# Gated block: powers ahead of GpSimd's divisions, gate and up products as three products of rounded parts

**Profile.** The page is one execution under the profiler, slowest core; times in us unless marked ns, Lnnn a source line. Parts: engine busy times, 40 slices in busy tenths (PEclk is TensorE's granted clock), DMA queues, the critical chain, the costliest instruction groups (busy, mean ns, idle before and its releaser), DMA issues. The chain is left out here.

```text
span 1427.6 us, 34694 instructions
## 1 busy us (share of the span) xinstructions
PE 1265.9 (89%) x12166; PEld 1058.4 (74%) x12166; DVE 964.3 (68%) x1987; ACT 760.1 (53%) x1371; POOL 672.8 (47%) x602
## 2 busy tenths in 40 slices
PE   5799999999999688459996899999999997766787
PEld 3688888888887467358874788888888886555455
DVE  5577777777777565456406677777777776565995
ACT  2577777777776211012143677777777775123111
POOL 2556656656654223044232566566566653324341
PEclk9999999999999885569998899999999999868998
DMA  6677776776774220625537577767767762100000
GB/s 198 175 203 188 182 195 177 184 203 177 186 171 103 47 48 3 208 63 182 181 111 227 165 192 181 194 177 186 200 178 185 199 149 66 35 1 3 0 12 19
DMA packets 106724, 198.31 MB, mean 139 GB/s; under 512 B 43662, under 2 KB 63791, under 8 KB 106641
## 3 DMA queue, kind: packets, MB, share of 16 engines
q1 hardware_dynamic: 105104, 193.32, 51.3%
q0 software_dynamic: 1536, 3.88, 0.9%
HBM read 88.26 MB, written 10.62 MB: 69 GB/s over the span
## 5 line engine op out<-in xcount | busy, mean ns | idle before, releaser
L844 POOL TENSOR_SCALAR cross_prob<-cross_prob,cross_inverse 128x1024 f32<-128x1024 f32 x256 | 288.7, 1128 | 348.3 <-DVE cross_inverse L593 348.3
L771 ACT ACTIVATE cross_prob<-cross_negated,cross_negmax 128x1024 f32<-128x1024 f32 x256 | 294.9, 1152 | 148.7 <-DVE cross_negmax L585 148.4
L585 DVE CUSTOM_DVE_ANT_0 cross_negated<-cross_scores,cross_bias 128x1024 f32<-128x1024 f32 x256 | 313.6, 1225 | 31.1 <-PE cross_scores L476 13.7
L489 PE MATMUL cross_turn<-ident,cross_prob 128*128 128x128 f32 x2048 | 270.9, 275 | 14.9 <-POOL cross_prob L844 11.8
L489 PEld LDWEIGHTS cross_turn<-ident,cross_prob 128*128 128x128 f32 x2048 | 240.9, 142 | 54.7 <-POOL cross_prob L844 15.8
L780 ACT COPY cross_probT<-cross_turn 128x512 f32<-128x512 f32 x256 | 149.6, 584 | 68.7 <-PE cross_turn L489 67.6
L476 PE MATMUL cross_scores<-cross_keys,cross_qbd 96*128 96x512 f32 x512 | 169.9, 414 | 12.6 <-POOL cross_qbd L836 12.6
L601 DVE COPY cross_probT<-cross_turn 128x512 f32<-128x512 f32 x256 | 175.6, 686 | 5.5 <-PE cross_turn L489 5.5
L824 POOL TENSOR_TENSOR cross_ctx_lo<-cross_raw,cross_ctx_hi 128x512 fp32r<-128x512 f32 x120 | 156.0, 1302 | 24.6 <-ACT cross_ctx_hi L747 24.6
L419 PE MATMUL cross_out<-cross_wv_hi,cross_ctx_lo 128*128 128x256 f32 x488 | 147.9, 303 | 0.0
L421 PE MATMUL cross_out<-cross_wv_hi,cross_ctx_hi 128*128 128x256 f32 x488 | 137.7, 282 | 0.0
(11 more groups left out here) (269 smaller groups left out, 2061.4 us busy)
## 6 DMA issues: line engine op xcount, KB each, us to landing
cross_keys<-cross_key_hi SPq DMA_DIRECT2D x512, 128.0 KB, 2.3
cross_raw<-in_ctxT SPq DMA_DIRECT2D x32, 1024.0 KB, 5.6
cross_keys<-cross_key_lo SPq DMA_DIRECT2D x256, 128.0 KB, 2.4
cross_bias<-bias_rows SPq DMA_DIRECT2D x32, 512.0 KB, 3.6
up_sb<-in_moe_w SPq DMA_DIRECT2D x8, 1024.0 KB, 9.8
down_sb<-in_moe_w SPq DMA_DIRECT2D x8, 1024.0 KB, 11.6
cross_stacked_q<-q_rows SPq DMA_DIRECT2D x90, 64.0 KB, 2.0
q_rows<-cross_negated SPq DMA_DIRECT2D x8, 256.0 KB, 2.4
```

The costliest lines, as they stand in the source:

```text
L489: last = pe.transpose(ps_t[part][:, k * P:(k + 1) * P], prob[n % 2][:, kt * P:(kt + 1) * P], ident)
L585: dve.tensor_tensor_reduce(negated[n % 2], ps_s[n % 2][:, :], bias_sb[par][:, :], -1.0, 3.0e38, ALU.add, ALU.min, negmax[:, n % 2:n % 2 + ...
L771: act.activation(prob[n % 2][:, :], negated[n % 2], ACT.Exp, bias=negmax[:, n % 2:n % 2 + 1], scale=-1.0, accum_out=total[:, n % 2:n % 2 + ...
L844: pool.tensor_scalar(prob[n % 2][:, :], prob[n % 2][:, :], inverse[:, n % 2:n % 2 + 1], 1.0, ALU.mult, ALU.mult).then_inc(prob_ready, 1)
```

**Old kernel.**

| what | us |
|---|---|
| time before, median of 3 runs (1421.0 to 1427.67) | 1421.72 |
| the profiled execution's own time | 1429.85 |
| its span | 1427.6 |
| rotation stage (second) | about 1240 to 1262 |
| gated block, first product to last addition | 1315.1 to 1425.5 |
| PE / DVE / POOL busy, 1370 to 1380 | 10.0 / 9.62 / 3.95 |
| PE / DVE / POOL busy, 1380 to 1390 | 9.32 / 9.66 / 3.78 |
| PE / DVE / POOL busy, 1410 to 1420 | 9.06 / 1.88 / 0.00 |
| granted clock 1320-1330, 1360-1370, 1400-1410, 1410-1420 | 0.69, 0.83, 0.79, 0.53 |
| 12 down products of a tile, at 1400.45, 1406.79, 1414.95, 1421.95 | 2.95, 5.75, 5.26, 3.05 |
| DVE: first operations (L1676) of the last two roundings | 0.52, 1.60 |

**Reference program.**

```python
def _L1_attn_ref(x, w_qkv, w_proj, b_proj):
    ...
    q = _apply_rope(q, cos, sin)
    k = _apply_rope(k, cos, sin)
    ...
    return out @ w_proj + b_proj

def _L1_ffn_ref(x, w_gate, w_up, w_down):
    def fp4_quant_dequant(x):      # blocks of 16 along the last dimension
        scale = jnp.max(jnp.abs(xb), axis=-1, keepdims=True) / 6.0
        scale = jnp.maximum(scale, jnp.float32(1e-12))
        xn = xb / scale
        idx = jnp.searchsorted(_MID, jnp.abs(xn))
        q = _GRID[idx] * jnp.sign(xn) * scale
        return q.reshape(shape)
    gate = fp4_linear(x, w_gate)   # fp4_linear quantizes both sides
    y = fp4_linear(x, w_up)
    h = jax.nn.silu(gate) * y
    return fp4_linear(h, w_down)
...
x = x + _L1_attn_ref(_layernorm(x, axis=-1), L1_attn_w_qkv, L1_attn_w_proj, L1_attn_b_proj)
x = x + _L1_ffn_ref(_layernorm(x, axis=-1), L1_ffn_w_gate, L1_ffn_w_up, L1_ffn_w_down)
```

**Change tried.** The rounding's two power operations become `powers`, after which GpSimd's next division may start (`powered`). Token pairs are divided and multiplied back on VectorE, no longer on GpSimd. Turned tokens are kept as a rounded part (`xq_hi`, ScalarE) and the remainder (`xq_lo`, VectorE), the gate and up weights likewise; each product becomes three. The weights are parted in `rope_block` by ScalarE and GpSimd, and the projection's bias is added to `x` there by GpSimd instead of in `gated_block`. The order of the lists changes: turned tokens and joins move. (What is left out of the diff are names, buffers and semaphores.)

```diff
@@ -947,6 +951,14 @@
             if b_row is None:
                 for parity in range(2):
                     pool.memset(value[parity][:, :, :], 0.0).then_inc(cleared, 1)
+            if residual is not None:
+                x, row = residual
+                for i in range(NT):
+                    pool.tensor_tensor(x[:, i, :], x[:, i, :], row, ALU.add)
+            if split is not None:
+                for i in range(NT):
+                    pool.wait_ge(split_hi, i + 1)
+                    pool.tensor_tensor(part(lo, i), part(whole, i), part(hi, i).bitcast(F32), ALU.subtract)
 
         @block.tensor
         def _(pe):
@@ -989,6 +1001,8 @@
                         act.copy(own(value[parity][:, i, :]), own(ps_v[i % 2][:, :])).then_inc(v_copied, 1)
                 if i:
                     copy_turn(i - 1)
+                if split is not None:
+                    act.copy(part(hi, i), part(whole, i)).then_inc(split_hi, 1)
             copy_turn(NT - 1)
 
         @block.vector
...
@@ -1670,11 +1684,15 @@
         n = n or self.width
         return eng.tensor_tensor(self.by_block(self.v[:, 0:n]), self.by_block(x), self.wide(self.inverse, slice(0, n // HD)), ALU.mult)
 
+    def powers(self, dve, c, power, n=None):
+        n = n or self.width
+        v, power = self.v[:, 0:n], power[:, 0:n]
+        c.link(dve.tensor_scalar(power.bitcast(U32), v.bitcast(U32), self.EXPONENT, None, ALU.bitwise_and))
+        return dve.tensor_scalar(power, power, 1.0, self.LAST_PLACE, ALU.max, ALU.mult)
+
     def round(self, dve, c, power, total, n=None):
         n = n or self.width
         v, power, total = self.v[:, 0:n], power[:, 0:n], total[:, 0:n]
-        c.link(dve.tensor_scalar(power.bitcast(U32), v.bitcast(U32), self.EXPONENT, None, ALU.bitwise_and))
-        c.link(dve.tensor_scalar(power, power, 1.0, self.LAST_PLACE, ALU.max, ALU.mult))
         c.link(dve.tensor_tensor(total, v, power, ALU.add))
         return dve.tensor_tensor(v, total, power, ALU.subtract)
...
@@ -1751,9 +1767,10 @@
                         if i:
                             pe.wait_ge(done, 2 * i - 1 + c)
                         for k in range(G):
-                            last = pe.matmul(banks[c][:, :], xqT[:, k, i * P:(i + 1) * P],
-                                             gate_upT[:, k, at + c * HW:at + (c + 1) * HW],
-                                             start=(k == 0), stop=(k == G - 1))
+                            rows, columns = slice(i * P, (i + 1) * P), slice(at + c * HW, at + (c + 1) * HW)
+                            pe.matmul(banks[c][:, :], xq_lo[:, k, rows], gate_up_hi[:, k, columns], start=(k == 0), stop=False)
+                            pe.matmul(banks[c][:, :], xq_hi[:, k, rows], gate_up_lo[:, k, columns], start=False, stop=False)
+                            last = pe.matmul(banks[c][:, :], xq_hi[:, k, rows], gate_up_hi[:, k, columns], start=False, stop=(k == G - 1))
                         last.then_inc(what, 1)
 
             def turn(i):
@@ -1782,20 +1799,20 @@
                 project(i)
             turn_tokens(0)
             gate_up(0)
+            turn_tokens(1)
             project(4)
             project(5)
-            turn_tokens(1)
             gate_up(1)
+            turn_tokens(2)
             project(6)
             project(7)
-            turn_tokens(2)
             for i in range(2, NT):
                 gate_up(i)
+                if i in (3, 5):
+                    turn_tokens(group_of[i] + 1)
                 turn(i - 2)
                 if i >= 3:
                     down(i - 3)
-                if i in (3, 5):
-                    turn_tokens(group_of[i] + 1)
             down(NT - 3)
             turn(NT - 2)
             down(NT - 2)
@@ -1822,7 +1839,7 @@
             def copy_tokens(k):
                 a, b = groups[k]
                 act.wait_ge(tokens_turned, k + 1)
-                act.copy(xqT[:, :, a * P:b * P], ps_x[:, :, 0:(b - a) * P]).then_inc(tokens_copied, 1)
+                act.copy(xq_hi[:, :, a * P:b * P], ps_x[:, :, 0:(b - a) * P]).then_inc(tokens_rounded, 1)
 
             copy_tokens(0)
             silu(0)
@@ -1831,9 +1848,9 @@
             copy_tokens(2)
             for i in range(2, NT):
                 silu(i)
-                copy_turn(i - 2)
                 if i in (3, 5):
                     copy_tokens(group_of[i] + 1)
+                copy_turn(i - 2)
             copy_turn(NT - 2)
             copy_turn(NT - 1)
 
...
@@ -1864,24 +1880,25 @@
                 part = xn[:, i, :]
                 c.link(tq.scales(dve, c, part, D))
                 c.link(tq.divide(dve, part, D))
+                c.link(tq.powers(dve, c, tpower, D))
                 c.link(tq.round(dve, c, tpower, ttotal, D))
-                tq.multiply(dve, part, D).then_inc(tokens_quantized_v, 1)
-
-            def token_scales(k):
+                tq.multiply(dve, part, D).then_inc(tokens_quantized, 1)
+
+            def quantize_pair(k):
                 c.wait()
-                if k == 2:
-                    dve.wait_ge(tokens_quantized_v, 2)
-                else:
-                    dve.wait_ge(tokens_quantized_p, k - 2)
-                tq.scales(dve, c, flat(xn[:, groups[k][0]:groups[k][1], :])).then_inc(tokens_scaled, 1)
-
-            def token_round(k):
-                dve.wait_ge(tokens_divided, k - 1)
-                if k == 2:
-                    dve.wait_ge(tokens_quantized_v, 2)
-                else:
-                    dve.wait_ge(tokens_rounded, k - 2)
-                tq.round(dve, c, tpower, ttotal).then_inc(tokens_rounded, 1)
+                dve.wait_ge(tokens_quantized, k)
+                part = flat(xn[:, groups[k][0]:groups[k][1], :])
+                c.link(tq.scales(dve, c, part))
+                c.link(tq.divide(dve, part))
+                c.link(tq.powers(dve, c, tpower))
+                c.link(tq.round(dve, c, tpower, ttotal))
+                tq.multiply(dve, part).then_inc(tokens_quantized, 1)
+
+            def rest_of_tokens(k):
+                a, b = groups[k]
+                dve.wait_ge(tokens_rounded, k + 1)
+                dve.tensor_tensor(xq_lo[:, :, a * P:b * P], ps_x[:, :, 0:(b - a) * P], xq_hi[:, :, a * P:b * P].bitcast(F32),
+                                  ALU.subtract).then_inc(tokens_copied, 1)
 
             def multiply(i):
                 for h in range(2):
@@ -1900,6 +1917,8 @@
                 dve.wait_ge(divided, i + 1)
                 if i:
                     dve.wait_ge(rounded, i)
+                q[i % 2].powers(dve, c, power).then_inc(powered, 1)
+                dve.wait_ge(powered, i + 1)
                 q[i % 2].round(dve, c, power, total).then_inc(rounded, 1)
 
             def add(i):
@@ -1913,40 +1932,39 @@
                 shift(pair)
             normalize(0)
             quantize_tile(0)
-            normalize(1)
-            dve.wait_ge(tokens_quantized_v, 1)
+            for i in range(1, 4):
+                normalize(i)
+            rest_of_tokens(0)
             quantize_tile(1)
-            normalize(2)
-            normalize(3)
-            token_scales(2)
+            quantize_pair(2)
+            rest_of_tokens(1)
             multiply(0)
-            token_round(2)
-            join(4)
-            join(5)
-            shift(2)
+            rest_of_tokens(2)
+            for pair in range(2, 4):
+                join(2 * pair)
+                join(2 * pair + 1)
+                shift(pair)
             multiply(1)
             round_hidden(0)
-            join(6)
-            join(7)
-            shift(3)
             normalize(4)
             normalize(5)
-            token_scales(3)
+            quantize_pair(3)
             multiply(2)
             round_hidden(1)
-            token_round(3)
             multiply(3)
+            rest_of_tokens(3)
             round_hidden(2)
             add(0)
             normalize(6)
             normalize(7)
-            token_scales(4)
+            quantize_pair(4)
             multiply(4)
             round_hidden(3)
             add(1)
-            token_round(4)
             for i in range(5, NT):
                 multiply(i)
+                if i == 5:
+                    rest_of_tokens(4)
                 round_hidden(i - 1)
                 add(i - 3)
             round_hidden(NT - 1)
@@ -1957,54 +1975,25 @@
 
         @block.gpsimd
         def _(pool):
-            def bias(i):
-                pool.tensor_tensor(x[:, i, :], x[:, i, :], b_row, ALU.add).then_inc(biased, 1)
-
             def root(pair):
                 at = slice(2 * pair, 2 * pair + 2)
                 pool.wait_ge(stat_step, pair + 2)
                 pool.tensor_tensor(rstd[:, at], shifted[:, at], power_[:, at], ALU.pow).then_inc(rooted, 1)
 
-            def token_divide(k):
-                pool.wait_ge(tokens_scaled, k - 1)
-                tq.divide(pool, flat(xn[:, groups[k][0]:groups[k][1], :])).then_inc(tokens_divided, 1)
-
```

(76 more changed lines are left out.)

**Estimate beforehand.** VectorE was taken to set the gated block's end from 1316 us, TensorE only the last 20 us. Net 3.5 us less on VectorE's path, plus 1 and 1 us, made 5.5 us less: 1421.7 to about 1416.5 us, range 1409 to 1424.

**Effect.** The edit cost 0.56% of the run time.

The changed kernel takes 1432.96 us (median of 11 runs), the kernel before 1424.79 us in the same rounds: ratio 1.0056, 95% interval 1.004 to 1.0071, slower by about 8 us. The profiled executions differ by less (1429.85 us before, 1431.41 us after). The one before began the rotation stage 4.15 us later (1236.05 against 1231.90 us), though no operation is changed up to there.

What follows compares the result with a forecast made beforehand.

Steps and rivals of the forecast that it cites:

- about 3.5 us less of work: VectorE's path in the gated block: about 11 us removed, 4.2 and 3.0 us added, net about 3.5 us less.
- the 5.5 us: Gated block up to 1390 us: some five hidden tiles lose about 1.1 us each of power scaling, GpSimd's division held back.
- 1 us on the last rounding but one: End of the gated block: the last rounding but one is also on the path, saving another 1 us.
- the 0 us for the rotation stage: Rotation stage: weight splitting and biases go to idle ScalarE and GpSimd time, costing 0 us.
- Tokens were to lose about 5 us: Gated block's five token groups: power operations shorten by about 5 us with bias additions and token operations gone from GpSimd.
- Token divisions and last products on VectorE, 4.2 us: Gated block: division and last product of three token pairs add 0.70 us each to VectorE, 4.2 us.
- Remainders, 3.0 us: Gated block: remainders of five token groups add 3.0 us to VectorE, three at about 0.7 and two at about 0.45.
- Three products instead of float32 ones, 1 us on the path: Gate and up products: a tile falls from 4.7 to 3.9 us, mostly hidden; the last tile's 1 us is saved.
- The way to the other side: Last groups: remainders make VectorE and TensorE wait, low clock lasts longer; 5 us more, 1427 us; slower by over 0.5%: 0.11.
- that room: Kernel's tail, last 20 us: could save more if TensorE kept its clock; no size given.

**Why the prediction was wrong.**

The main cause of the 8 us: VectorE, which sets the pace of the gated block, was given work (4.2 us of token divisions and last products, 2.9 us of remainders with 2.8 us of new waiting), while the contention with GpSimd that was to pay for it only changed its place: the scaling and the subtraction of the hidden tiles took 18.8 us together before and take 18.8 us now. Up to its last gate-up multiplication VectorE is busy 80.0 us and idle 12.9 us, before 76.4 and 8.5 us, 8.0 us more in all, where about 3.5 us less of work was forecast. (Outside that stretch a longer rotation stage, some 5 us, and a shorter tail, some 4 to 5 us, nearly cancel in the traces.) The step that failed first is the 5.5 us, with 1 us on the last rounding but one, that holding GpSimd's divisions back was to take off VectorE. Two smaller ones failed with it: the 0 us for the rotation stage, and the order of the lists, which had no term in the sum.

- **Holding GpSimd's division back until the powers are done was to save 5.5 us on the path, and 1 us more on the last rounding but one: wrong.** The price read for the uncontended scaling, 0.53 us, was right; that nothing else would then meet the division was not. VectorE's addition and subtraction of two SBUF operands take turns with GpSimd's division as the scaling did: the division grew from 1.59 to 2.03 us, the subtraction from 0.89 to 1.96 us. Scaling and subtraction together take 18.8 us before and 18.8 us after. Holding back the divisions alone gave a ratio of 0.9982 (0.9964 to 0.9999), where 5.5 to 6.5 us would be 0.9954 to 0.9961, just outside it, with the same 85 us up to the last multiplication as before; and taking that wait out of the changed kernel left its ratio at 1.0056. The Trainium skill (SBUF — State Buffer, Who interferes with whom) says that an instruction of VectorE "with two SBUF inputs contends with a GpSimd instruction that reads SBUF", and that the one to issue first keeps the shared ports for its whole length. The trace agrees: the division needs 1.24 us after the addition's end, the subtraction 0.75 us after the division's.
- **Tokens were to lose about 5 us of the same contention: size near, reason wrong for the pairs.** The pairs' power operations fell from 5.7 to 2.6 us, and those of the two single tiles by 0.8 us, their division by 0.5 us. But with the token work moved and the order kept, the pairs' stayed at 5.7 us: GpSimd's hidden-tile work had been in their way. It was the changed order that freed them, and it gave the gain back: normalization takes 4.9 us and not 4.0, beside GpSimd's last products, and against the kernel with the token work moved and the order kept, the one with order and gate changed (float32 products) has VectorE busy 1.5 us less and idle 5.5 us more. So little of the 5 us shows in the time: what the single tiles lost is seen where only the rotation stage's work was changed, 84.3 us up to the last multiplication and not 84.9.
- **Token divisions and last products on VectorE, 4.2 us: right.** They measure 4.2 us busy, and moving them alone, on top of the rotation stage's new work, raised the ratio from 1.0011 to 1.0037, 3.7 us. Without a saving from the gate nothing pays for them.
- **Remainders, 3.0 us: too small.** Busy they are 2.9 us; VectorE also waits 2.8 us for ScalarE's rounded copy ahead of two of them, and TensorE's products wait for VectorE. Leaving them out made the changed kernel 4.4 us faster (1.0056 to 1.0025).
- **Three products instead of float32 ones, 1 us on the path: too small.** With all else as changed and no remainders, float32 products take 1430.89 us and three rounded ones 1428.82 us; by the ratios 3.3 us. The spacing was foreseen well, 0.16 us for 352 columns; what is spared on the path is more than the last tile's; which tiles it comes from was not separated. Together, three products and remainders cost 1.1 us.
- **Weight splitting and bias in idle time of the rotation stage, 0 us: wrong in the trace.** VectorE's two-input operations there run 0.69 us before and up to 1.30 us after, and its stretch grows from 23.6 to 28.7 us. That part alone, with the bias additions gone from the gated block, measures only 1.6 us over before (−0.9 to 3.8). In the traces some 5 us reach the gated block: from the stage's first copy to the block's first product it is 79.1 and 76.6 us in the two kernels without this part and 82.1 to 84.0 us in the seven with it. Some 4 us come back at the very end: from the last multiplication on it is 25.4 us in both without it and 20.2 to 21.5 us in all seven with it, as TensorE's low clock ends earlier there or does not come. The prediction named that room (the tail could save more if TensorE kept its clock) without a price; why the clock differs stays open.
- **The way to the other side was named (VectorE and TensorE waiting for each other, the low clock), at 1427 us.** It exists, but the remainders are only a part of it. By the lists, a token pair is now quantized whole ahead of the next hidden tile, so the last product of a hidden tile is later, and TensorE, whose list has a turn there ahead of the next gate and up, idles: 11.0 us for such products and not 5.1, and 9.1 us already without remainders and with float32 products. The mean granted clock up to the last multiplication is 0.85 and not 0.94. The chain of waits of the changed kernel, start us, us, what:

```profile
1385.55 1.97 DVE gated_gated_q_v L1697
1387.52 0.07 issue
1387.59 1.40 POOL gated_hidden L1701
1388.98 0.04 issue
1389.03 1.54 PE gated_t L1786 x6
1390.57 5.05 PE gated_y L1794 x12
```

  TensorE had been idle 4.02 us before that turn; the granted clock behind it is 0.50, and its 12 down products take 5.05 us where they take about 2.8 at the full clock. With order and gate changed on top of the moved token work the traces show 4.0 us more up to the last multiplication, the times 1.6 us, within their noise.

By the ratios the steps are: rotation stage +1.6 us, token work on VectorE +3.7, order and gate +1.6, three products −3.3, remainders +4.4, in all +8.0. A step is certain to about 3.4 us (an estimate, from the intervals of two kernels), so the first and the third are within their noise and the second and the fourth at its edge; the traces give +3.3 us to the second, −4.7 us to the fourth and +6.0 us to the last, up to the last multiplication. What each owes to the clock was not tried.

Some of the prediction's numbers were off by themselves. 5.5 and 5 us are 10.5 us, written as 11, and 1421.7 less 5.5 is 1416.2. It started from the median of 3 runs, 1421.7 us, where the kernel before took 1424.8 us beside the changed one, so some 3 us of the miss lie in the start. VectorE's 9.5 to 9.7 us of every 10 hold from 1340 us on; it is 9.2 us in 1320 to 1330 and 8.4 us in 1330 to 1340.

**What to carry to other kernels.**

Before a wait is added to keep two engines apart, list every operation of the pacing engine that the other one can exclude: if the next one in the list is of that kind, the wait only moves. Here the whole rounding is of that kind, and the sum stayed at 18.8 us whichever of its operations met the division. Work taken off GpSimd cost VectorE its full length here, 4.2 us, as the contention that was to repay it came from other work of GpSimd; find in the timeline which GpSimd operation stands beside the stretched one before counting on it. Idle room on GpSimd beside a VectorE full of two-input operations was not free room: it lengthened the rotation stage by 5.1 us. And look at a change of order by itself, with the waits of all engines: here it took 1.5 us of work off VectorE and added 5.5 us of waiting.

**What the runs showed of the hardware.**

VectorE's two-input operations on SBUF and GpSimd's take turns: 704 columns 0.89 us alone and 1.96 us with a division ahead, 512 columns 0.69 us and up to 1.30 us. So do the power operations, which have one input in SBUF: 704 columns 0.53 us alone and 1.59 us with a division ahead, 512 columns 0.43 us alone and 1.50 us beside one of its products. A multiplication of VectorE with one operand in PSUM is not held: 0.94 us for two of 352 columns at 1365.66 in the changed kernel, while GpSimd's last product ran from 1365.81 to 1367.20, the same 0.94 us as at 1359.05 with GpSimd idle. Rounded products of 352 columns follow each other every 0.16 us at the full clock (granted 1.00 at 1400 to 1410 in the changed kernel) and every 0.29 us at the low one (0.50 at 1361 to 1364); at the full clock three of them take 0.49 us where a float32 product takes 0.59 us.
